# 64-row attention products on both row halves with weighted tokens, and convolution column groups holding upper and lower output rows

**Profiler page.** The page is one execution under the profiler, slowest core; times in us unless marked ns, Lnnn a source line. Parts: engine busy times, 40 slices in busy tenths (PEclk is TensorE's granted clock), DMA queues, the critical chain, the costliest instruction groups (busy, mean ns, idle before and its releaser), DMA issues. The chain is left out here.

```text
span 644.0 us, 13534 instructions
## 1 busy us (share of the span) xinstructions
PE 536.8 (83%) x5665; PEld 354.6 (55%) x5665; DVE 310.9 (48%) x444; ACT 296.9 (46%) x544; POOL 145.4 (23%) x121
## 2 busy tenths in 40 slices
PE   2508797999999989999999799999999978934594
PEld 1205565666756665666666556665665653422464
DVE  3125674365647565646564766644662442212124
ACT  1215444465656557563656575546544443312210
POOL 4200052033123321513051433030321132031000
PEclk9999887599879999995899999859997985685569
DMA  9489895466366555744484566355520000003806
GB/s 212 84 195 219 195 225 132 112 168 141 87 155 148 120 123 145 185 108 104 111 185 111 134 155 163 80 134 141 121 57 9 1 1 1 8 2 70 231 3 130
DMA packets 32282, 75.79 MB, mean 118 GB/s; under 512 B 21718, under 2 KB 23639, under 8 KB 25879
## 3 DMA queue, kind: packets, MB, share of 16 engines
q1 hardware_dynamic: 27336, 72.85, 48.4%
q10 hardware_dynamic: 4880, 2.01, 1.3%
HBM read 64.69 MB, written 7.01 MB: 111 GB/s over the span
## 5 line engine op out<-in xcount | busy, mean ns | idle before, releaser
L708 DVE TENSOR_TENSOR wring<-stage 96x640 f32<-96x640 f32 x192 | 160.8, 866 | 116.8 <-ACT stage L557 105.6
L877 PE MATMUL psum<-wring,zring 96*64 96x160 f32 (+4 forms) x1728 | 157.3, 321 | 18.2 <-DVE wring L708 18.0
L877 PEld LDWEIGHTS psum<-wring,zring 96*64 96x64 f32 x1728 | 123.5, 157 | 47.9 <-issue 45.2
L749 PE MATMUL psum<-kT,qT 64*128 64x512 f32 (+2 forms) x192 | 92.9, 596 | 12.1 <-ACT prob L613 6.2
L583 ACT ACTIVATE pT<-psum 128x512 f32<-128x512 f32 (+2 forms) x96 | 46.7, 487 | 99.6 <-PE psum L762 99.2
L564 ACT ACTIVATE zring<-psum 96x768 f32<-96x768 f32 x64 | 51.5, 805 | 85.0 <-PE psum L844 85.0
L673 DVE TENSOR_REDUCE negmax<-psum 128x1 f32<-128x128 f32 (+3 forms) x64 | 48.4, 757 | 82.2 <-PE psum L752 81.8
L844 PE MATMUL psum<-kern,img 64*32 64x192 f32 x1536 | 67.4, 384 | 7.8 <-ACT img L213 3.6
L749 PEld LDWEIGHTS psum<-kT,qT 64*128 64x128 f32 x192 | 35.6, 214 | 43.5 <-issue 33.4
L762 PE MATMUL psum<-const,prob 128*128 128x128 f32 x288 | 53.6, 300 | 6.7 <-ACT pT L583 6.0
L613 ACT ACTIVATE prob<-psum,negmax 128x128 f32<-128x128 f32 (+3 forms) x64 | 47.0, 734 | 5.7 <-DVE negmax L673 4.7
(11 more groups left out here) (116 smaller groups left out, 571.7 us busy)
## 6 DMA issues: line engine op xcount, KB each, us to landing
stage<-near SPq DMA_DIRECT2D x192, 288.0 KB, 4.7
w<-in_w SPq DMA_DIRECT2D x1, 2080.0 KB
tok<-in_x SPq DMA_DIRECT2D x8, 256.0 KB, 5.5
img<-img SPq DMA_DIRECT2D x8, 256.0 KB, 3.1
images<-img SPq DMA_DIRECT2D x8, 256.0 KB, 3.7
w<-in_w SPq DMA_DIRECT2D x1, 2048.0 KB
near<-tents SPq DMA_DIRECT2D x32, 45.0 KB
shifts<-offT SPq DMA_DIRECT2D x8, 128.0 KB, 5.1
```

Of the source, the lines that this page charges most:

```text
L708: dve.tensor_tensor(rows[:, ky, :, place], stage[0:KX, q % STG, ky, 1:, :], stage[0:KX, q % STG, ky, 0, :].unsqueeze(1).to_broadcast([KX, ...
L749: pe.matmul(psum[:, score_bank(t, a) + h, 0:n], qT[:, t * P:(t + 1) * P], kT[:, h * HB:h * HB + n], start=True, stop=(h < t // 4))
L877: ins = pe.matmul(psum[C * e:C * e + C, 2 + half, (lo % 16) * W:(lo % 16 + n) * W], zring[0:KX, q % ZRING, i % 2 * 2 + e, ky * C:(ky + 1) ...
```

**Starting point.**

| | before |
|---|---|
| median of 3 runs | 646.66 us |
| the profiled execution's own time | 645.75 us |
| its span | 644.0 us |
| PE busy | 536.8 us (83%) |
| VectorE / ScalarE / GpSimd busy | 310.9 / 296.9 / 145.4 us |
| granted TensorE clock, mean | 0.856 |

**Task.**

```python
# x: (8, 32, 32, 64)
g = group_norm(x)                                # 32 groups of 2 channels, per image
offsets = conv3x3(g, offset_w) + offset_b        # 18 per pixel: dy, dx of 9 taps
val = bilinear(g, pixel + tap + (dy, dx))        # (b, h, w, 9, 64), zero outside the image
x = x + einsum('bhwkc,kcf->bhwf', val, kernel) + bias
t = x.reshape(8, 1024, 64)
n = layer_norm(t)
q, k, v = n @ Wq + bq, n @ Wk + bk, n @ Wv + bv
t = t + softmax(causal(q @ k.T / 8)) @ v
n = layer_norm(t)
logits = n @ gate_w.T + gate_b                   # (8, 1024, 32)
# softmax over the tokens; each of 32 experts takes its 8 best tokens of an image,
# pools them, runs a small gelu MLP and adds the result back to these tokens
```

**Patch.** The convolution's two column halves now take source rows `i` and `31-i` and hold the upper and lower 16 output rows, in one bank that alternates by image; the fold becomes four transposes. The weights fill a buffer for the whole image, in the order of pieces 0, 7, 1, 6, ..., and four pieces instead of two are made ahead. In the attention, even and odd token tiles stay on partitions 0 to 63 and 64 to 127; the scores of a block are one product on each row half, each into a bank of its own, with one further masked block for even query blocks. `Wq` and `Wk` are multiplied once at the start (`wA`), channel 0 of the normalised tokens is a constant 1 that carries the biases, `Wv` is applied after the weighting, and its product also gives the row sum. Logits go straight to their place, with no DMA. The table of constants shrinks. The diff, cut:

```diff
-    WN = K * REACH * RROWS * W
+    STG, ZRING = 3, 3
+    RROWS = H
+    W_AHEAD = 4
+    TURN = [g // 2 if g % 2 == 0 else PIECES - 1 - g // 2 for g in range(PIECES)]
+    WN = K * REACH * RROWS
+    PT_AT, PT_ALL = (0, 5 * P, 11 * P, 18 * P), NCH * K * P
...
+        wring = sb("wring", [P, WN, W])
         zring = sb("zring", [P, ZRING, BR, K * C])
-        conv_sb = sb("conv_sb", [P, 2 * HB])
...
-        ln = sb("ln", [P, NT, C])
-        channels = sb("channels", [P, T])
-        lnT = channels[0:C + 1, :]
-        now = slice(P - E, P)
-        qT = sb("qT", [C, T])
-        kT = sb("kT", [C, T])
-        v = sb("v", [P, NT, C])
+        u = sb("u", [P, 2, NT, C])
...
+        keys = sb("keys", [P, HB])
+        keys2 = sb("keys2", [P, HB])
+        wA = sb("wA", [P, P])
+        asked = sb("asked", [P, 2, HB])
         negmax = sb("negmax", [P, NT])
...
-        pT = sb("pT", [P, DEEP, T])
+        pT = sb("pT", [P, PT_ALL])
...
+            n = (t // 2 + 1) * P
+            return psum[:, score_bank(t, a):score_bank(t, a) + 2, 0:n]
+
+        def column(j):
+
+            return (j % 2) * HB + j // 2 * P
...
+        def conv_bank(b):
+
+            return 2 + b % 2
...
+        def add_halves_to_tokens(dve, b, done):
+            x1 = tok[:, b, :, :].rearrange("p (h q) f -> p q h f", h=2)
+            dve.tensor_tensor(x1, psum[:, conv_bank(b), :].rearrange("p (q h f) -> p q h f", h=2, f=C), x1,
+                              ALU.add).then_inc(done, 1)
...
-                taps = near[b, p, K * kx:K * kx + K, :].rearrange("a n -> (a n)").unsqueeze(0)
+                taps = near[b, TURN[p], K * kx:K * kx + K, :].rearrange("a n -> (a n)").unsqueeze(0)
...
+        def pool_norm(pool, a, before):
+
+            pool.wait_ge(s["ln2"], before)
+            norm.gpsimd(pool, tok[:, image(a)], u[:, a % 2, :, 1:], a, s["ln"], s["pv"],
+                        ONE + max(a - 1, 0) * (NT // 2), 1)
...
+        def pool_norm2(pool, a, before):
+
+            pool.wait_ge(s["ln"], before)
+            norm2.gpsimd(pool, tok[:, image(a)], ln2[:, image(a)], a, s["ln2"], s["xt2"], ONE + a)
...
+        def conv_leave(act, b):
+
+            act.wait_ge(f["mm"], 2 * PIECES * (b + 1))
             if b > 0:
                 act.wait_ge(f["xo"], b)
-            act.activation(conv_sb[:, half * HB:(half + 1) * HB], psum[:, 2 + half, :], ACT.Identity,
-                           bias=kbias[:, 1:2]).then_inc(f["conv_ok"], 1)
+            act.activation(conv_sb[:, :], psum[:, conv_bank(b), :], ACT.Identity,
+                           bias=kbias[:, 0:1]).then_inc(f["conv_ok"], 1)
...
+        def keep_channels(act, kept, done):
+            act.activation(kept[:, :], psum[:, 4, :], ACT.Copy).then_inc(done, 1)
...
+                act.activation(asked[:, 0, :], psum[:, 4, :], ACT.Copy).then_inc(s["q_sb"], 1)
...
             if t is not None:
                 act.wait_ge(s["mx"], ONE + a * NT + t + 1)
-                if t == 0:
-                    act.wait_ge(s["rs"], ONE + a)
-
-                act.activation(prob[:, t % 2, 0:(t + 1) * P], wide(t, a)[:, 0:(t + 1) * P], ACT.Exp,
-                               bias=negmax[:, t:t + 1], accum_out=rsum[:, 0, t:t + 1]).then_inc(s["ex"], 1)
+                act.activation(prob[:, t % 2, :].rearrange("p (h n) -> p h n", h=2)[:, :, 0:(t // 2 + 1) * P], wide(t, a),
+                               ACT.Exp, bias=negmax[:, t:t + 1]).then_inc(s["ex"], 1)
...
+                group, rows = logit_place(a)
                 act.wait_ge(s["lg"], ONE + a + 1)
-                act.wait_ge(s["lg_ok"], ONE + 16 * a)
-                act.activation(channels[now, :], wide(0, a)[now, :], ACT.Copy).then_inc(s["lg_sb"], 1)
+                act.activation(logits[group][rows, :].rearrange("e (q h p) -> e h q p", h=2, p=P),
+                               psum[rows, 4:6, :].rearrange("e h (q p) -> e h q p", p=P), ACT.Identity,
+                               bias=gate[rows, E:E + 1]).then_inc(s["lg_sb"], 1)
...
+
+        att = oT.rearrange("p (t f) -> p t f", f=C)
 
...
-                dve.tensor_copy(kT[:, :], psum[C:P, 4:6, :].rearrange("c a q -> c (a q)")).then_inc(s["k_sb"], 1)
+                dve.tensor_copy(asked[:, 1, :], psum[:, 5, :]).then_inc(s["k_sb"], 1)
...
+                dve.tensor_reduce(negmax[:, t:t + 1], wide(t, a), AX.XY, ALU.max, negate=True).then_inc(s["mx"], 1)
+
...
             if n == AT_OUT + 2:
+                weighted = psum[:, 6:8, 0:NT // 2 * VW].rearrange("p k (i f) -> p k i f", f=VW)
+                share = rsum[:, :].rearrange("p (k i) -> p k i", k=2)
                 dve.wait_ge(s["ot"], ONE + a + 1)
+                dve.reciprocal(share, weighted[:, :, :, C]).then_inc(s["rs"], 1)
                 dve.wait_ge(s["rs"], ONE + a + 1)
-                dve.tensor_tensor(att[:, :, :], psum[:, 7, :].rearrange("p (t f) -> p t f", f=C),
-                                  rsum[:, 1, :].unsqueeze(2).to_broadcast([P, NT, C]), ALU.mult).then_inc(s["at"], 1)
+                dve.tensor_tensor(att[:, :, :].rearrange("p (k i) f -> p k i f", k=2), weighted[:, :, :, 0:C],
+                                  share.unsqueeze(3).to_broadcast([P, 2, NT // 2, C]), ALU.mult).then_inc(s["at"], 1)
                 dve.wait_ge(s["at"], ONE + a + 1)
                 dve.tensor_tensor(tok[:, image(a)], tok[:, image(a)], att[:, :, :], ALU.add).then_inc(s["x2"], 1)
...
-            rows = wring[0:KX, 0:WN].rearrange("p (k d r) -> p k d r", k=K, d=REACH)
-            place = slice(q % RING * PW, (q % RING + 1) * PW)
+            rows = wring[0:KX].rearrange("p (k d r) w -> p k d (r w)", k=K, d=REACH)
+            before, g = q // PIECES - 1, q % PIECES
+            place = slice(TURN[g] * PW, (TURN[g] + 1) * PW)
             if ky == 0:
                 dve.wait_ge(f["tx"], q + 1)
-                if q >= RING:
-                    dve.wait_ge(f["mm"], 2 * (q - RING + 1) + 2)
+                if before >= 0:
+
+                    dve.wait_ge(f["mm"], 2 * PIECES * before + 4 * (min(g // 2 + 1, 3) + 1))
             dve.tensor_tensor(rows[:, ky, :, place], stage[0:KX, q % STG, ky, 1:, :],
                               stage[0:KX, q % STG, ky, 0, :].unsqueeze(1).to_broadcast([KX, REACH, PW]),
                               ALU.mult).then_inc(f["w_ok"], 1)
...
+                        q = PIECES * b + g + W_AHEAD
                         if 0 <= n - AT_PAIR[2 * g] < K and q < NG4:
...
-            for h in range(t // 4 + 1):
-                n = min(HB, (t + 1) * P - h * HB)
-                pe.matmul(psum[:, score_bank(t, a) + h, 0:n], qT[:, t * P:(t + 1) * P], kT[:, h * HB:h * HB + n],
-                          start=True, stop=(h < t // 4))
-
-            pe.matmul(wide(t, a)[:, t * P:(t + 1) * P], exact[:, 0, :], exact[:, 1, :], start=False, stop=True).then_inc(s["sc"], 1)
+            bank, i, odd = score_bank(t, a), t // 2, t % 2
+            query = slice(i * P, (i + 1) * P)
+            for h in range(2):
+                n = (i + 1 - (h > odd)) * P
+                if n:
+                    pe.matmul(psum[:, bank + h, 0:n], asked[C * h:C * h + C, odd, query],
+                              keys[C * h:C * h + C, 0:n], start=True, stop=(h != odd), skip_group_check=True)
+            if not odd:
+
+                pe.matmul(psum[:, bank + 1, query], exact[:, 0, :], exact[:, 2, :], start=(t == 0), stop=True,
+                          skip_group_check=True)
+            pe.matmul(psum[:, bank + odd, query], exact[:, 0, :], exact[:, 1, :], start=False, stop=True,
+                      skip_group_check=True).then_inc(s["sc"], 1)
...
             if n == 0:
-                pe.wait_ge(s["v_sb"], ONE + a + 1)
+                pe.wait_ge(s["at"], ONE + a)
...
-                                   prob[:, t % 2, (j + m) * P:(j + m + 1) * P], ident)
+                                   prob[:, t % 2, column(j + m):column(j + m) + P], ident)
...
-                        ins = pe.matmul(psum[C * h:C * h + C, 7, t // 2 * P:(t // 2 + 1) * P], v[:, j, :],
-                                        pT[:, (t + h) % DEEP, j * P:(j + 1) * P],
+                        ins = pe.matmul(psum[C * h:C * h + C, 7, t // 2 * P:(t // 2 + 1) * P], u[:, a % 2, j, :],
+                                        pT[:, PT_AT[(t + h) % DEEP] + j * P:PT_AT[(t + h) % DEEP] + (j + 1) * P],
                                         start=(j == 0), stop=(j == t + h))
...
             if n == AT_QKV:
                 pe.wait_ge(s["lnT"], ONE + a + 1)
                 for h in range(2):
-                    ins = pe.matmul(psum[:, 4 + h, :], wqk[:, :], lnT[:, h * HB:(h + 1) * HB],
+                    ins = pe.matmul(psum[:, 4 + h, :], wA[C * h:C * h + C, :], keys[C * h:C * h + C, :],
                                     start=True, stop=True)
                 ins.then_inc(s["qk"], 1)
-                pe.wait_ge(s["pe"], ONE + a * NCK)
-                for t in range(NT):
```

(123 more changed lines are left out.)

125 lines of the change are left out of this document (44 added, 81 removed).

**Predicted.** The prediction took TensorE to bound the kernel where the change acts. From 646.7 us it took 65 us of work, added 22 for the chain and 6 at the start, and took 5 at the tail: 605 us, 8 in 10 between 582 and 630.

**After the run.** The edit cost 6.9% of the run time.

The changed kernel takes 684.42 us, the median of ten runs (679.6 to 689.47), against 646.98 us before (median of ten, 636.83 to 662.66). The ratio is 1.0688, with a 95% interval of 1.0617 to 1.0759: slower by about 7%. The medians are over all runs, while this ratio and those further down leave out slow runs, those over 1.5% above the fastest of the same kernel, of which the kernel before had several.

What follows compares the result with a forecast made beforehand.

Steps and rivals of the forecast that it cites:

- Work taken from TensorE is mostly time: Steady turns: TensorE, busy 63.5 and 66.3 us of 68 us, sets the time, so removing its work shortens the kernel.
- The overlap of the two row halves: Attention scores: products on two row halves run at once, so only the wider half counts, 5.2 us less per image.
- The sum of 65 us less TensorE work: Score, q, k, gate and v savings against added masks: about 8.1 us per image, 65 us for eight.
- the fold against the wider output product: Convolution's fold removed, attention's output product widened: the two were to roughly cancel.
- The 22 us given back for an exposed chain: Attention: score, maximum, exponential, next score has less TensorE work to hide behind, and exponentials and maxima widen; 22 us added.
- The start: Before the first convolution product: two more pieces of weights, six multiplications of 866 ns, and their loads, about 6 us more.
- The tail: Last image's end: the logits' DMA, token copy and v copy are saved, about 5 us less.
- The sentence for the other side: Attention: score row halves do not overlap and shorter products leave TensorE waiting at a lower clock; about 650 us.

**Why the prediction was wrong.**

The forecast was 605 us, faster by over 2% with a chance of 0.88. Measured were 684.42 us.

**The main cause.** The loads of weights came late: ScalarE stood idle for 102.5 us before them, instead of 18.9 us. The new order of output rows makes the convolution need four pieces of weights (four image rows each) before its first product instead of two, and so every piece is loaded and worked on two pieces earlier relative to the convolution. The pieces of the next image are made from its own offsets, and neither the schedule that makes these offsets nor the place of the queue's other waits was moved. The exponentials and copies behind ScalarE's wait kept TensorE waiting: 33.4 us before scores (6.2 before) and 34.7 us before transposes (6.0 before). Two edits that touch no arithmetic show it. In the load queue, copying the next image's normalised pixels to the other 64 partitions after piece 6 instead of piece 4 brought the kernel from 684.42 to 643.65 us. Making the next image's offsets four steps earlier as well brought it to 625.4 us, faster than before. The two halves of the change, each alone, ran in 598.37 us (attention) and 713.69 us (convolution), against 644.3 us. That it is the lead of four pieces, and not another part of the new convolution, that makes the loads late is read from the diff and from where the queue stood; no run changed the lead alone.

**"Work taken from TensorE is mostly time" was the step that failed.** The work went nearly as counted, and the time did not follow. It was concluded from TensorE's 63.5 and 66.3 us of 68 us. That was right for the old order, where the loads had slack, and the attention part alone shows it: TensorE's busy time fell by 65.5 us (536.8 to 471.3) and the time by 46 us. But the share of TensorE in the kernel before says nothing about how much slack a wait has that another part of the change moves. The sum had no term for the convolution part in the steady turns. It removes that slack, and alone costs 69 us, of which the later start is 8.1 us (first product at 55.8 instead of 47.7 us).

**The overlap of the two row halves was right.** It was argued from the row products, 1536 records of 384 ns in 67.4 us, which lie on three column groups as well as two row halves and so did not show the row halves alone. In the changed kernel the scores' 240 records of 535 ns take 59.6 us. The scores were to lose 5.2 us per image, 41.6 us, and lost 33.3 us; with the attention part alone, at nearly the old clock (0.851), they took 57.0 us and lost 35.9 us. The gate product, halved in the same way, went from 17.0 to 9.1 us with as many records of nearly the same mean (658 and 651 ns). The Trainium skill ("TensorE: Matmul & The Clock Gate", Part 3: Packing small matmuls — row/col tiling) says that products addressed to different tiles of the array, told apart by row and column groups, run concurrently. This trace agrees for two row halves, with the numbers just given.

**The sum of 65 us less TensorE work was nearly right.** 55.5 us were measured in the changed kernel and 65.5 us with the attention part alone. One term of the sum was wrong, the fold against the wider output product, which were to cancel: in the changed kernel the fold's 15.9 us became 5.2 us of transposes, and the output product went from 5.2 to 9.3 us, 6.6 us less together. Work that did not change took longer there, at a lower clock: the products over the value tiles (the 576 records on the transposed probabilities) take 51.5 us in the changed kernel at a mean granted clock of 0.796, 45.5 us with the attention part alone at 0.851, and 46.7 us in the kernel before at 0.856. In the changed kernel's steady turns TensorE was without work for 13 to 16 us of every 68 us, and the mean clock was 0.80 to 0.82; before, it was without work for 1 to 5 us, at 0.85 to 1.00. In one of these turns the clock was at its lower level from 266 to 285 us, a stretch that holds a stall, and 24 row products took 1.52 us there and 0.87 us at the upper level later in the turn. How much of the 38 us by which the span grew the lower clock makes was not separated from the waits.

**The 22 us given back for an exposed chain named a wrong mechanism.** The chain of score, maximum, exponential and next score was to lie open because of shorter products. With the attention part alone the scores wait 4.0 us for the exponential, less than before (6.2 us). The 33.4 us of this wait in the changed kernel come from the late loads; with the copy of the normalised pixels later and the next image's offsets earlier it is 7.3 us. The size was nearly right all the same, by luck: with the attention part alone TensorE lost 65.5 us of work and was idle 17.8 us more (125.0 against 107.2 us). Of that, 11.7 us are another wait that this part brings: the first scores of an image wait 15.9 us, against 4.2 us before, for VectorE to copy out the second half of the product with `wA`, which takes the place of q and k. In the changed kernel, where this wait is 16.7 us, VectorE first divides and adds the output of the image before (from 262.68 us), and the copy comes behind it (264.25 us).

**The start was mis-sized a little: 6 us forecast, 9.2 us measured.** Two more pieces were counted as six multiplications of 866 ns. In the start of the changed kernel the multiplications of one piece begin at 40.54, 44.59, 48.62 and 52.65 us: a piece costs 4.03 us, and two pieces are 8.1 us. What sets these 4.03 us is the loading: the loads of the first three pieces are all issued by 37.1 us, and from 37 to 57 us the DMA engines are busy throughout and move 217 to 221 GB/s. With the convolution part alone the first product is later by just these 8.1 us. The rest, 1.1 us, comes from the attention part: TensorE waits for ScalarE's copy of `wA` before the first convolution product, and ScalarE makes it at 56.54 us, behind its work on the fifth piece, though the fourth piece's multiplications end at 54.94 us.

**The tail was mis-sized in the good direction: 5 us less forecast, 13.1 us less measured** (from the last convolution product to the end, 644.0 - 506.0 against 681.9 - 557.0).

**The sentence for the other side named another way and a smaller time**, about 650 us, by row halves that do not overlap. They did overlap. The lower granted clock that it names did come, at 0.796 against 0.856, but beside waits for late loads. That a load could come late was not among the ways considered, though the diff had it: the pieces made ahead go from 2 to 4 (`W_AHEAD`), and the steps at which the next image's offsets are made stay where they are.

A wait of one transfer held the transfers behind it in the same queue. In one turn of the changed kernel the loads behind the waiting copy of the normalised pixels were issued only from 303.63 us on, although the buffer of the first was free at 293.68 us, and moving the copy back by two pieces cut the queue's wait for the normalised image from 93.2 to 26.3 us. The Trainium skill ("DMA: Bandwidth & Descriptors", Anatomy of one DMA — SWDGE (gpsimd) path) says, where it describes transfers issued by GpSimd, that any semaphore wait happens on the issuing sequencer before dispatch. This case, whose loads are issued by SyncE, agrees with the times just given.

What stays open: with both edits the full change takes 625.4 us, 27 us more than the attention part alone. The later start accounts for 7.7 us of it (first product at 56.8 against 49.1 us). The remainder goes with waits that are still there (31.3 us of ScalarE for loads against 16.4 us, 11.7 us of TensorE for the copy of the normalised pixels against 5.2 us), but no run separates them. The earlier offsets were run only together with the later copy, so what they are worth alone is open too.

**What to carry to other kernels.**

When a change makes one pipeline stage run further ahead, list what that stage reads and when in the schedule each of it is made: the slack that counts is that of the first item of the next unit, and it shrinks by the extra lead. Look at what stands in front of it in the same in-order queue, since a wait for something not yet needed delays everything behind it. After such a change the profile may blame an innocent line (here the scores waiting for the exponential); follow the idle time through the in-order engine to the load, and read the queue's own waits.

**What the runs showed of the hardware that was not expected.**

That the granted clock did not follow the busy share of a stretch. In five successive stretches of 68 us of the changed kernel (116 to 456 us) TensorE was busy for 52 to 55 us and was granted 0.76 to 0.82; in the next one it was busy for 54.6 us and was granted 0.92. The kernel before was granted 0.83 to 0.85 in the stretches in which TensorE was busy for 66 to 67 us, and 0.99 and 1.00 in those with 63 us. With the copy of the normalised pixels later TensorE was busy for 58.2 us of a stretch at 0.81, and with the next image's offsets earlier as well for 58.2 us at 0.92. A mean over a stretch mixes times at 1.2 and at 2.4 GHz, so a turn has to be read in shorter pieces, as above. Which gaps bring the clock down was not tested.
